# Nine steps' states turned by TensorE and scaled with C by ScalarE in the last segment of a state-space scan

### What is the reference?

```python
def step(h, inp):
    dt_t, B_t, C_t, x_t = inp
    dA = jnp.exp(dt_t[..., None] * A)
    h = dA * h + (dt_t * x_t)[..., None] * B_t[:, None, :]
    y = jnp.einsum('bds,bs->bd', h, C_t)
    return (h, y)
...
return jnp.swapaxes(ys, 0, 1) + xi * D
...
y = y * jax.nn.silu(z)
return jnp.einsum('bld,ed->ble', y, out_w)
```

### What does the change do?

In the last segment the kinds of steps are set by a string per pair: V (VectorE's product), P (GpSimd's), A (a new kind). Nine steps are A: four in the first pair, five in the second. Five of them were VectorE's products and four GpSimd's, by the counts (V from 20 to 18 and 17, P from 12 to 10 and 10 of 32). An A step is scanned into hS; TensorE turns it by four transposes into side1; ScalarE scales the turned state, four 128x128 pieces, with C's turned rows as a per-partition scale, behind the decay of five steps on; TensorE adds it eight steps on. The fourth PSUM bank for decays is therefore given up after the segment's first seven steps. C's rows are turned once, at the end of the segment before.

```diff
-UPAIRS, CBUF, PBUF, DABUF, HBUF = 3, 4, 3, 3, 4
+UPAIRS, CBUF, PBUF, DABUF, HBUF, TBUF = 3, 4, 3, 3, 4, 2
+SCALED, ADDED = 5, 8
+KINDS = ["VPVPVPVVPVPVPVVPVPVPVVPVPVPVVVVV"] * (2 * NSEG - 2) + ["VPVPVPVVPVAVPVAVPVPAVPVPVAVPVVVV",
+                                                                "VPVAVPVPVAVPVAVPVPVAVPVAPVPVPVVV"]
...
     if seg == NSEG - 1:
-        return True
+        return m < 7
     return m == SSTEP - 1 or (seg > 0 and (m < 7 or 29 <= m < 35))
...
-    order = []
-    for n in range(pair * PSTEP, (pair + 1) * PSTEP):
-        if not on_pool(n):
-            order.append(n)
-        if n - LATE >= pair * PSTEP and on_pool(n - LATE):
-            order.append(n - LATE)
+    first, order = pair * PSTEP, []
+    for n in range(first, first + PSTEP + LATE):
+        if n < first + PSTEP and not on_pool(n):
+            order.append((n, False))
+        if n - LATE >= first and on_pool(n - LATE):
+            order.append((n - LATE, True))
+        if n - ADDED >= first and turned(n - ADDED):
+            order.append((n - ADDED, True))
     return order
 
 
...
+        def turn_rows(e):
+
+            yield 62
+            e.wait_ge(s_bcc, NSEG)
+            e.wait_ge(s_dtc, DB * (NSEG - 1) + 1)
+            for q in range(HALF // P):
+                mm = e.transpose(S1[:, q * 2 * DS:(q + 1) * 2 * DS], sc.bcr[:, q * P:(q + 1) * P],
+                                 g.ident[0:2 * DS, 0:2 * DS])
+            mm.then_inc(s_tb, 1)
+
+        def keep_rows(e):
+
+            yield 62
+            e.wait_ge(s_tb, 1)
+            e.activation(sc.bT[:, :, :].rearrange("p q s -> p (q s)"), S1[:, 0:HALF // P * 2 * DS],
+                         ACT.Copy).then_inc(s_bt, 1)
+
+        def turn_state(e, n):
+
+            k, i = kept_steps(n), turned_steps(n)
+            e.wait_ge(s_sc, n + 1)
+            if i:
+                e.wait_ge(s_hs, i)
+            else:
+                e.wait_ge(s_bt, 1)
+                read(e, SPARED[-1])
+            for q in range(HALF // P):
+                part = slice(q * P, (q + 1) * P)
+                mm = e.transpose(S1[:, part], hS[:, k % HBUF, part], g.ident[:, :])
+            mm.then_inc(s_ht, 1)
+
+        def scale_state(e, n):
+
+            i, at = turned_steps(n), DS + n // 2 % DS
+            e.wait_ge(s_ht, i + 1)
+            if i >= TBUF:
+                e.wait_ge(s_at, i - TBUF + 1)
+            for q in range(HALF // P):
+                part = slice(q * P, (q + 1) * P)
+                a = e.activation(sc.hT[i % TBUF][:, part], S1[:, part], ACT.Identity, scale=sc.bT[:, q, at:at + 1])
+            a.then_inc(s_hs, 1)
+
...
+                        if seg == NSEG - 2:
+                            e.wait_ge(s_bt, 1)
...
-                    stays = past is not None and on_pool(past) and place(past)[0] // 2 == seg // 2
+                    stays = past is not None and kind(past) != "V" and place(past)[0] // 2 == seg // 2
...
+                    if n >= SCALED and turned(n - SCALED):
+                        scale_state(e, n - SCALED)
...
-                    if on_pool(n):
-                        k = pool_steps(n)
+                    if kind(n) != "V":
+                        k = kept_steps(n)
                         if k >= HBUF:
-                            e.wait_ge(s_hp, k - HBUF + 1)
+                            past = KEPT[k - HBUF]
+                            e.wait_ge(s_hp, pool_steps(past) + 1) if on_pool(past) else e.wait_ge(s_ht, turned_steps(past) + 1)
                         e.tensor_tensor_scan(hS[:, k % HBUF, way], a[:, way], uB[:, r % UPAIRS, b, way], 0.0,
...
-                    for i, n in enumerate(summed(pair)):
+                    for n, late in summed(pair):
                         if n % 2 == begun and begun < 2:
 
                             skip(e, pair, begun)
                             begun += 1
-                        if on_pool(n):
+                        if turned(n) and not late:
+                            turn_state(e, n)
+                        elif turned(n):
+                            k = turned_steps(n)
+                            e.wait_ge(s_hs, k + 1)
+                            add(n, sc.hT[k % TBUF][:, :], s_at, True)
+                        elif on_pool(n):
                             k = pool_steps(n)
...
-                        side.advance(pair % 2 * PSTEP + i + AHEAD)
+                        side.advance((n + (0 if not late else LATE if on_pool(n) else ADDED)) % SSTEP + AHEAD)
```

More of the change, by code:

```diff
@@ L1306, in finish, with kind, turned, turned_steps @@
         self.advance(NEVER - 1)
+def kind(n):
+    return KINDS[n // PSTEP][n % PSTEP]
 def on_pool(n):
-    return n % PSTEP % 7 in (1, 3, 5) and n % PSTEP < PSTEP - LATE
+    return kind(n) == "P"
+def turned(n):
+    return kind(n) == "A"
 def pool_steps(n):
-    full, part = divmod(n, PSTEP)
-    return full * sum(on_pool(i) for i in range(PSTEP)) + sum(on_pool(i) for i in range(part))
+    return sum(on_pool(i) for i in range(n))
+def turned_steps(n):
+    return sum(turned(i) for i in range(n))
+def kept_steps(n):
+    return pool_steps(n) + turned_steps(n)
 def vector_steps(n):
-    return n - pool_steps(n)
+    return n - kept_steps(n)
+KEPT = [n for n in range(STEPS) if kind(n) != "V"]
+TURNED = [n for n in range(STEPS) if turned(n)]
 def place(n):
@@ L1422, in mamba @@
     s_dd, s_yt, s_yb = map(sem, "dd yt yb".split())
+    s_tb, s_bt, s_ht, s_hs, s_at = map(sem, "tb bt ht hs at".split())
     s_da, s_ub, s_sc, s_hv, s_hp, s_av, s_ap, s_sk, s_g, s_om, s_oa = map(
@@ L1645, in side_tensor, with own_tensor @@
         def side_tensor(e, seg):
+            rows = [turn_rows(e)] if seg == NSEG - 2 else []
+            return in_turn(*rows, own_tensor(e, seg))
+        def own_tensor(e, seg):
             k = seg + 1
@@ L1737, in copy_sum @@
             e.wait_ge(s_ap, pool_steps(last))
+            if turned_steps(last):
+                e.wait_ge(s_at, turned_steps(last))
             if pair:
@@ L2023, in side_scalar @@
             own = first_scalar(e) if seg == 0 else middle_scalar(e, seg) if seg < NSEG - 1 else last_scalar(e)
-            return in_turn(sums_scalar(e, seg), own)
+            rows = [keep_rows(e)] if seg == NSEG - 2 else []
+            return in_turn(sums_scalar(e, seg), own, *rows)
         def split_vector(e, i):
@@ L2144, in _ @@
                                 e.wait_ge(s_ap, k - PBUF + 1)
-                            e.tensor_tensor(hP[:, k % PBUF, :], hS[:, k % HBUF, :], RC[:, row % CROWS, :],
+                            e.tensor_tensor(hP[:, k % PBUF, :], hS[:, kept_steps(m) % HBUF, :], RC[:, row % CROWS, :],
                                             ALU.mult).then_inc(s_hp, 1)
@@ L2352, in _ @@
                                              ALU.mult, ALU.add).then_inc(s_sc, 1)
-                    if n and not on_pool(n - 1):
+                    if n and kind(n - 1) == "V":
                         product(n - 1)
@@ L2369, in _, with add @@
             def _(e):
-                def add(n, at, done):
-                    if n // PSTEP == LASTPAIR:
+                def add(n, at, done, is_turned=False):
+                    if (n // PSTEP == LASTPAIR) != is_turned:
                         mm = e.matmul(ya[n % 2][:, :], g.ident[:, :], at, start=False, stop=False, skip_group_check=True)
@@ L2821, in build @@
             sc.dgd = in_place("skip_diag", [P, DB, P])
+            sc.bT = in_place("rows_turned", [P, HALF // P, 2 * DS])
             sc.lh, sc.ll = lh, ll
@@ L2835, in build @@
             sc.dtr, sc.e1 = c.over("dtr", [P, HALF], g.feat), c.over("e1", [P, 2, HALF], g.feat, skip=8 * HALF)
-            sc.bcr = c.over("bcr", [2 * DS, HALF], g.feat, skip=12 * HALF)
+            sc.bcr = c.over("bcr", [2 * DS, HALF], g.feat, skip=4 * HALF)
             def first_weights():
@@ L2843, in build @@
             hh, hl = (c.sb(mm, n, [P, KC, T], F32R) for n in ("hh", "hl"))
+            sc.hT = [c.over("h_turned0", [P, HALF], wt.w_in), c.sb(mm, "h_turned1", [P, HALF])]
             xn = c.over("ln3_xn", [P, NB, D], sc.u)
```

### What does the profiler show before the change?

The page is one execution under the profiler, slowest core; times in us unless marked ns, Lnnn a source line. Parts: engine busy times, 40 slices in busy tenths (PEclk is TensorE's granted clock), DMA queues, the critical chain, the costliest instruction groups (busy, mean ns, idle before and its releaser), DMA issues. The chain is left out here.

```text
span 915.2 us, 13487 instructions
## 1 busy us (share of the span) xinstructions
PE 760.4 (83%) x3806; PEld 494.8 (54%) x3806; DVE 767.8 (84%) x1263; ACT 541.0 (59%) x1301; POOL 656.9 (72%) x454
## 2 busy tenths in 40 slices
PE   4888987899999993897868689886988766877998
PEld 2466655466666662445555465454645544432686
DVE  3688866678889995969979999999999999999843
ACT  2688854544444442577678877677875775652332
POOL 3188852477777783229989999999999999994000
PEclk9999997899999997899979689999999988799999
DMA  4000008599889845416547566666656566562001
GB/s 118 1 1 1 0 20 319 208 414 351 299 279 336 322 141 176 105 49 163 160 143 198 163 144 161 189 158 170 146 162 193 156 167 162 162 156 52 1 1 47
DMA packets 67347, 141.77 MB, mean 155 GB/s; under 512 B 12688, under 2 KB 23312, under 8 KB 65104
## 3 DMA queue, kind: packets, MB, share of 16 engines
q1 hardware_dynamic: 56432, 117.62, 43.2%
q0 software_dynamic: 6048, 18.59, 5.7%
q10 hardware_dynamic: 4800, 4.78, 1.5%
HBM read 129.92 MB, written 11.04 MB: 154 GB/s over the span
## 5 line engine op out<-in xcount | busy, mean ns | idle before, releaser
L2135 POOL TENSOR_TENSOR uB<-u,rows_B 128x1024 f32<-128x1024 f32 x127 | 298.1, 2355 | 0.0
L2351 DVE TENSOR_TENSOR_SCAN da<-da,uB 128x512 f32<-128x512 f32 x145 | 175.0, 1220 | 12.4 <-ACT da L2232 10.6
L2376 PE MATMUL ya<-ident,hV 128*128 128x128 f32 x560 | 97.8, 305 | 46.7 <-DVE hV L2247 46.6
L2145 POOL TENSOR_TENSOR hP<-hS,rows_C 128x512 f32<-128x512 f32 x96 | 121.9, 1270 | 8.7 <-PE ya L2376 3.6
L2376 PEld LDWEIGHTS ya<-ident,hV 128*128 128x128 f32 x560 | 72.0, 154 | 98.8 <-DVE hV L2247 73.3
L2348 DVE TENSOR_TENSOR_SCAN hS<-da,uB 128x512 f32<-128x512 f32 x86 | 103.7, 1205 | 6.2 <-issue 2.9
L1232 PE MATMUL gups<-wring,xT 128*128 128x448 f32 x252 | 104.9, 539 | 0.0
L1140 POOL DMA_INDIRECT xg<-x_rows,li x63 | 71.3, 1131 | 37.1 <-issue 14.6
L2247 DVE TENSOR_TENSOR hV<-da,rows_C 128x512 f32<-128x512 f32 x145 | 96.9, 668 | 0.8 <-DMA rows_C<-bc_rows 0.8
L1147 POOL DMA_INDIRECT y_rows<-y,yi x63 | 71.3, 1132 | 21.2 <-issue 18.0
L2231 ACT ACTIVATE da<-zero 128x2 f32<-128x2 f32 x145 | 25.0, 173 | 101.0 <-DVE hV L2247 100.1
(11 more groups left out here) (432 smaller groups left out, 1740.2 us busy)
## 6 DMA issues: line engine op xcount, KB each, us to landing
rows_B<-bc_rows SPq DMA_DIRECT2D x128, 256.0 KB, 3.7
rows_C<-bc_rows SPq DMA_DIRECT2D x128, 256.0 KB, 4.4
wring<-in_moe_own SPq DMA_DIRECT2D x31, 704.0 KB, 6.6
wring<-in_moe_two SPq DMA_DIRECT2D x16, 1024.0 KB, 14.8
rows_sum<-y_rows SPq DMA_DIRECT2D x6, 512.0 KB, 8.4
lut_i<-in_lut_idx SPq DMA_DIRECT2D x1, 2160.0 KB, 8.8
x<-in_x SPq DMA_DIRECT2D x4, 256.0 KB, 3.2
x_rows<-xnw ACTq DMA_DIRECT2D x1, 1024.0 KB, 14.5
```

Source lines behind the costliest of these rows:

```text
L2135: e.tensor_tensor(uB[:, r % UPAIRS, :, :], u[:, d:d + 2, :], RB[:, r % BROWS, :].unsqueeze(1).broadcast_to([P, 2, HALF]), ALU.mult).then_i ...
L2145: e.tensor_tensor(hP[:, k % PBUF, :], hS[:, k % HBUF, :], RC[:, row % CROWS, :], ALU.mult).then_inc(s_hp, 1)
L2351: e.tensor_tensor_scan(a[:, way], a[:, way], uB[:, r % UPAIRS, b, way], 0.0, ALU.mult, ALU.add).then_inc(s_sc, 1)
L2376: mm = e.matmul(ya[n % 2][:, part], at[:, part], g.ident[:, :], start=False, stop=False, is_transpose=True, skip_group_check=True)
```

### What were the times without the change?

| | before |
|---|---|
| median of 3 runs | 917.36 us (917.22 to 919.16) |
| profiled execution | 916.91 us, span 915.2 us |
| PE busy | 760.4 us (83%) |
| DVE (VectorE) busy | 767.8 us (84%) |
| ACT (ScalarE) busy | 541.0 us (59%) |
| POOL (GpSimd) busy | 656.9 us (72%) |

### Did it help?

Change in run time: +1.2%.

| | before | after |
|---|---|---|
| median | 917.72 us (10 runs) | 927.99 us (8 runs) |
| ratio to before, 95% interval | | 1.0122 (1.0103 to 1.0141) |
| profiled execution | 916.91 us, span 915.2 us | 931.95 us, span 930.2 us |

The kernel became 10.3 us slower. The profiled execution of after is 15.0 us longer in its span, because the part ahead of the scan, which the change does not touch, happened to take 4.9 us more in it: VectorE's first scan starts at 411.07 us before and at 415.93 us after. In the other traces of this study that start lies between 409.9 and 415.8 us with nothing changed ahead of it. So the traces are compared by stretches inside the scan.

A forecast was written before the change was run, and what follows sets the result against it. The prediction took GpSimd and VectorE, both full in the last segment, to bound the kernel, GpSimd by a hair. From 917.4 us it took 3.4 us saved and added 1.0 us for scalings: about 915.0 us, range 912.2 to 918.2.

The forecast's parts named there:

- the sum: Whole kernel: 917.4 us, less 3.4 us saved, plus 1.0 us for scalings, giving about 915.0 us.
- TensorE's turns are cheap and off the path: Last segment, TensorE: turning the states was claimed to cost little and not lengthen the path; no size given.
- Turning C's rows may hold one decay for some tenths: TensorE's turn of C's rows: might hold up one ScalarE decay by some tenths of a us.
- The relief of 3.0 to 3.5 us: Last segment: VectorE loses five products, GpSimd four; the shorter relief limits the gain, 3.0 to 3.5 us.
- The overlap by which the prediction took 3.3 us down to 3.0 us: VectorE, last segment: five products of 0.67 us make 3.3 us, nearer 3.0 us since its instructions overlap a little.
- The costs that the prediction feared most: Last segment: ScalarE's scalings with three decay banks make scans wait, 0.1 to 0.2 us for each of nine, about 1 us.
- The strongest rival: Last segment: each scaling delays a decay 0.7 us, 6.3 against 3.4 us saved, about 920.3 us; slower by over 0.2%: 0.17.
- The reading that a row's releaser may be the wrong one: Last segment: VectorE's scan at 824.00 us, idle 0.60 us; trace names ScalarE's decay, GpSimd's end at about 823.9 fits better.

### Why was the prediction wrong?

Predicted were 915.0 us (912.2 to 918.2), faster; measured were 927.99 us, 1.2% slower.

**The main cause was not in the sum at all.** The change also altered, for all eight pairs, the counter that releases TensorE's side work (the projections and other products placed between the adds), from the number of products added to the number of the step, one to two steps earlier. The prediction took TensorE as off the path ("TensorE's turns are cheap and off the path") and looked at the last segment only. With this one line changed in the kernel before, and nothing turned, the kernel took 923.66 us against 917.03 us, a ratio of 1.0068 (1.0048 to 1.0088): 6.6 us. With the old release put back in the changed kernel it took 923.40 us against 927.99 us, 4.6 us less. The turned steps with the old release cost 6.4 us over before. That and 6.6 us are more than the whole 10.3 us; one reason is seen in the traces: the early release also brings C's turned rows earlier, which saves 1.7 us (below). TensorE takes its list in order, so a side product placed before its input exists holds up every finished product behind it. With the one line changed, its waits for ScalarE rose from 27.2 to 50.4 us over the scan and GpSimd's waits for TensorE from 3.6 to 9.6 us. GpSimd and VectorE had been busy for 414.85 and 410.28 of the 429 us of the scan, and have little slack to take that back. The Trainium skill, in "PSUM — Partial Sum Buffer", section "Engine vs sequencer instructions", says that the queues of ScalarE, VectorE and GpSimd are strictly first in, first out, and that TensorE's MATMULs start in program order, though a weight load can overlap those under way. The traces agree: after the change TensorE stood 4.19 us before one side product of the seventh pair, whose bank ScalarE had not yet emptied, and GpSimd 5.50 us behind it.

**"Turning C's rows may hold one decay for some tenths" was mis-sized, and left out of the sum.** With the release put back as before, ScalarE waited 3.21 us for the turned rows at the end of the third segment, and the time from the fifth pair's gate to the sixth's was 55.6 us against 52.4 us before. With the rows also turned two steps earlier it was 53.9 us, and ScalarE waited 1.49 us, as it did in the changed kernel itself. ScalarE normally runs ahead of VectorE by the spare banks; one wait for something that TensorE does behind VectorE's products takes that lead away just ahead of two table loads and a pass over 2048 columns, 4.5 us in which ScalarE writes no decay.

**The relief of 3.0 to 3.5 us was sized right, but waits for TensorE took it.** With the release put back VectorE's busy time fell from 50.76 to 49.65 us in the seventh pair and from 46.11 to 43.97 us in the last, 3.25 us in all. The overlap by which the prediction took 3.3 us down to 3.0 us is not in the rows it cites but in the timeline of before: a product of 0.67 us starts at 729.76 us, the next scan at 730.35. In the last pair the waits ahead of two scans went as well, and the time from gate to gate fell by 1.4 us although the gate at its end newly waited 1.80 us for TensorE's last adds. In the seventh pair VectorE's idle time rose from 0.2 to 4.6 us, where the prediction had no term for TensorE: 1.76 us for the projection, and 2.80 us at the gate, where the sum was held until the last turned product, eight steps late, was added behind projection products. That pair took 54.2 us against 50.9 us before, and 55.6 us in the changed kernel. With the rows turned two steps earlier and the projection's second half moved away as well, the gate's wait fell from 3.24 to 0.72 us in the trace, but the median did not fall (923.89 us against 921.09 us), so how much of the total hangs on it is not settled.

**The costs that the prediction feared most did not come.** Four scalings took 1.14 us (estimated 1.1 us); one took 360 ns, not the 280 ns estimated, but they overlap. They fitted into ScalarE's idle time, 28.5 us of which was left. The strongest rival, three banks and each scaling delaying a decay by 0.7 us, 6.3 us in all, would have given 920.3 us by another mechanism: giving up the fourth bank alone took 916.98 us against 917.03 us, a ratio of 0.9996 (0.9971 to 1.0020). With the release put back no scan behind the segment's eighth step waited for a decay; in the changed kernel one did, for 0.30 us, behind a scaling that had itself waited for TensorE.

**The reading that a row's releaser may be the wrong one held.** In the kernel with the release alone changed a scan stood 2.41 us, put down to ScalarE's decay, and started at 614.89 us, 0.08 us after GpSimd's product with B had ended.

TensorE's granted clock does not explain the loss: over the profiled execution it was 0.934 before and 0.937 with the release alone changed, and in the seventh pair 0.78 before and 0.82 in the changed kernel. Not tested: the new place of the B and C rows in memory and the added buffer. They are part of the kernels with turned steps and the old release, whose first five stretches equal those of before to within about 0.3 us, so no cost of theirs is seen there. Not tested either: the new order of kinds, in which GpSimd's last product of the seventh pair comes one step later, and which may have a share in the wait at the gate.

### What carries over to other kernels?

When an edit adds entries to an engine's list, look at what counts those entries: a loop index used as a timer for interleaved work is part of the schedule, and changing it moves that work everywhere, also where the edit does nothing. An engine that is a quarter idle can still hold up full ones, if its list is in order and an entry stands ahead of its input. Before moving work to it, follow who waits behind each new entry, and compare the lists of all engines in the stages that should not have changed.

### What did the runs show that was not expected?

The stretches of the scan repeat to about 0.3 us from kernel to kernel where the lists are the same (53.1 to 53.3 us for stretch 3 in seven of the eight kernels), while the untouched part ahead of the scan varied by 6 us (409.9 to 415.9 us) in the profiled executions. A difference of 5 us between two spans says little here; a difference of 1 us in a stretch says much.

One line's shift of one to two steps in TensorE's list cost 6.2 us in a scan of 428 us, although TensorE was busy for only 334.81 of 435 us there.
